# The first expert's weights loaded later, their high halves made before the hand-over, one low half ahead of the index

## What was changed

The request for the first expert's weights moves from SyncE's step 32 to its step 37 (`BATCH + 1 + LAG["peaked"]`). ScalarE makes the two high halves at the end of its attention part, after the last scores; in their old place stands a one-column Gelu. VectorE makes the low half of `w1` ahead of the index, and that of `w2` once the rows of the first expert have been gathered.

```diff
--- before.py
+++ after.py
@@ -408,9 +408,9 @@
                         step(Step(sp, SP_FIRST + j, i, kept_values))
                 for r in range(BATCH, BATCH + 3 + LAG["output"]):
                     step(Step(sp, r, None, {}))
-                    if r == BATCH:
-
-                        kept_rows = BATCH - 2 - LAG["output"]
+                    if r == BATCH + 1 + LAG["peaked"]:
+
+                        kept_rows = BATCH - 1 + LAG["peaked"] - LAG["output"]
                         sp.wait_ge(S["xn2"], 2 * WEIGHT // D)
                         for b in range(NB):
                             sp.wait_ge(s_kept[b], 16 * len(range(b, kept_rows, NB)))
@@ -606,6 +606,10 @@
                     values(st, 1, turn[0], "values")
 
                 pipeline(act, step)
+                act.wait_ge(S[f"score{CHUNKS - 1}"], BATCH)
+                for layer, (arrived, high) in enumerate(((s_w1_in[0], "w1h"), (s_w2_in[0], "w2h"))):
+                    act.wait_ge(arrived, 32)
+                    nc.scalar.activation(first_part(2 * layer), first_raw(layer), ACT.Copy).then_inc(T[high], 1)
 
             @block.vector
             def _(dve):
@@ -1241,9 +1245,8 @@
                         if f == 4:
                             rows_high(x)
 
-                for layer, (arrived, high) in enumerate(((s_w1_in[0], "w1h"), (s_w2_in[0], "w2h"))):
-                    act.wait_ge(arrived, 32)
-                    nc.scalar.activation(first_part(2 * layer), first_raw(layer), ACT.Copy).then_inc(T[high], 1)
+                nc.scalar.activation(hidden[0][:, 0:1], eps[:], ACT.Gelu)
+                act.drain()
                 rows_high(Expert(act, -1, None, {}))
                 experts(act, step)
 
@@ -1327,10 +1330,14 @@
                         if f == 7:
                             weight_low(x, w2_raw, w2_h, w2_l, 1, "w2h", "w2l")
 
-                index_of(Expert(dve, -1, None, {}), 1)
-                for layer, (high, low) in enumerate((("w1h", "w1l"), ("w2h", "w2l"))):
+                def first_low(layer, high, low):
                     dve.wait_ge(T[high], 1)
                     nc.vector.tensor_tensor(first_part(2 * layer + 1), first_raw(layer), first_part(2 * layer).bitcast(F32), ALU.subtract).then_inc(T[low], 1)
+
+                first_low(0, "w1h", "w1l")
+                index_of(Expert(dve, -1, None, {}), 1)
+                dve.wait_ge(s_rows_in[0], 16 * RT)
+                first_low(1, "w2h", "w2l")
                 start = Expert(dve, -1, None, {})
                 rows_low(start)
                 experts(dve, step)
```

## The program it belongs to

```python
x = x + attention(layernorm(x), ctx, ctx, Wq, bq, Wk, bk, Wv, bv, Wo, bo)   # x (32, 100, 256), ctx (32, 361, 256), 16 heads
x = x + ffn(layernorm(x), router_w, router_b, w1, b1, w2, b2)               # 3200 tokens
...
# ffn: top 2 of 16 experts for each token, capacity 500 rows an expert
h = gelu(einsum('ecd,edf->ecf', packed, w1) + b1[:, None, :])               # w1 (16, 256, 1024)
expert_out = einsum('ecf,efd->ecd', h, w2) + b2[:, None, :]                 # w2 (16, 1024, 256)
out = (gathered * gate_weight).reshape(tokens, 2, 256).sum(axis=1)
```

## Where the time went without the edit

| what | before |
| --- | --- |
| median time | 1060.82 us |
| profiled execution: time, span, mean granted clock | 1061.15 us, 1059.2 us, 0.95 |
| busy share of TensorE, VectorE, ScalarE, GpSimd | 88%, 63%, 56%, 60% |
| TensorE busy of 15 us, clock: 500 to 515 / 515 to 530 / 530 to 545 / 545 to 560 us | 14.16, 1.00 / 11.81, 1.00 / 10.64, 0.77 / 14.65, 1.00 |
| `q_stack<-neg_max_t`, issue to landing, us: 505 to 523 / 523 to 541 | 2.0 / 8.7 |
| last ScalarE instruction of the attention part, start | 632.15 us |
| first GpSimd instruction after the barrier, start | 641.87 us |
| `held<-held` L1361 on GpSimd, ns, least / median / most of 16 | 188 / 190 / 2062 |
| gather `rows_in` L1363 on GpSimd, ns, least / median / most of 64 | 1207 / 1252 / 3096 |
| first Gelu's table load on ScalarE (L1235) | 1.28 us at 664.04 us |

### Profiler output for the unedited kernel

The page is one execution under the profiler, slowest core; times in us unless marked ns, Lnnn a source line. Parts: engine busy times, 40 slices in busy tenths (PEclk is TensorE's granted clock), DMA queues, the critical chain, the costliest instruction groups (busy, mean ns, idle before and its releaser), DMA issues. The chain is left out here.

```text
span 1059.2 us, 25020 instructions
## 1 busy us (share of the span) xinstructions
PE 930.4 (88%) x8740; PEld 825.0 (78%) x8740; DVE 668.1 (63%) x1695; ACT 593.4 (56%) x1316; POOL 635.0 (60%) x704
## 2 busy tenths in 40 slices
PE   2659999999999999999889851899999999999993
PEld 1558888888888888888777730799988999998993
DVE  3435877787787878777656632465666666656651
ACT  1437676767677676767654521455555555555551
POOL 4834666667666666667642335256665777666645
PEclk9889999999999999999988865899999999999997
DMA  4455566566665666656644003155555655665533
GB/s 118 124 143 137 139 134 153 128 152 141 140 149 133 149 136 148 137 144 148 165 112 99 18 17 110 35 133 153 137 132 127 157 139 130 151 152 128 132 65 39
DMA packets 120044, 131.98 MB, mean 125 GB/s; under 512 B 47634, under 2 KB 101573, under 8 KB 120002
## 3 DMA queue, kind: packets, MB, share of 16 engines
q1 hardware_dynamic: 79036, 110.89, 41.3%
q0 software_dynamic: 37312, 17.19, 10.1%
q10 hardware_dynamic: 3654, 3.34, 1.1%
HBM read 60.30 MB, written 15.37 MB: 71 GB/s over the span
## 5 line engine op out<-in xcount | busy, mean ns | idle before, releaser
L642 DVE TENSOR_REDUCE neg_max<-peak_ps 100x1 f32<-100x362 f32 x512 | 259.5, 527 | 131.8 <-PE peak_ps L846 128.2
L533 ACT ACTIVATE probs<-score_ps 120x400 f32<-120x400 f32 (+1 forms) x384 | 190.4, 507 | 102.2 <-PE score_ps L826 99.6
L846 PE MATMUL peak_ps<-k_all,q_stack 96*100 96x362 f32 x512 | 183.3, 365 | 6.5 <-DVE neg_max L642 5.2
L826 PE MATMUL score_ps<-q_stack,k_all 128*120 128x200 f32 (+1 forms) x768 | 158.7, 290 | 25.9 <-DMA q_stack<-neg_max_t 25.3
L1235 ACT ACTIVATE hidden<-hid_ps,b_sb 128x500 f32<-128x500 f32 x128 | 86.7, 678 | 161.4 <-PE hid_ps L1174 144.8
L826 PEld LDWEIGHTS score_ps<-q_stack,k_all 128*120 128x120 f32 (+1 forms) x768 | 122.6, 187 | 53.0 <-issue 30.5
L1351 POOL DMA_INDIRECT out_x<-rows_out,token x64 | 140.5, 2195 | 18.9 <-issue 18.9
L1312 DVE TENSOR_TENSOR hid_l<-hidden,hid_h 128x500 fp32r<-128x500 f32 x128 | 86.0, 672 | 37.8 <-ACT hid_h L1237 37.6
L1363 POOL DMA_INDIRECT rows_in<-token_rows,index x64 | 92.2, 1440 | 18.4 <-issue 18.4
L846 PEld LDWEIGHTS peak_ps<-k_all,q_stack 96*100 96x100 f32 x512 | 86.3, 170 | 13.9 <-DVE neg_max L642 12.1
L1190 PE MATMUL out_ps<-k_all,hid_h 128*125 128x256 f32 x512 | 94.2, 282 | 2.5 <-DVE hid_l L1312 2.5
(11 more groups left out here) (146 smaller groups left out, 2102.2 us busy)
## 6 DMA issues: line engine op xcount, KB each, us to landing
x_all<-in_w SPq DMA_DIRECT2D x16, 1024.0 KB
w_raw<-in_w SPq DMA_DIRECT2D x16, 1024.0 KB, 5.1
q_stack<-q_hl SPq DMA_DIRECT2D x256, 50.0 KB, 3.3
ctx_in<-in_ctx_t SPq DMA_DIRECT2D x32, 362.0 KB, 6.1
k_all<-k_h SPq DMA_DIRECT2D x128, 90.5 KB, 3.0
k_all<-k_l SPq DMA_DIRECT2D x128, 90.5 KB, 2.5
k_all<-k_all SPq DMA_DIRECT2D x64, 181.0 KB, 2.6
q_stack<-q_stack SPq DMA_DIRECT2D x64, 100.0 KB, 2.1
```

The lines of the kernel that those rows point to most:

```text
L533: nc.scalar.activation(probs[u % RING][0:n, :], score_ps[u % 2][0:n, 0:4 * TOK], ACT.Exp).then_inc(S[f"exp{u}"], 1)
L642: nc.vector.tensor_reduce(neg_max[b][:, h:h + 1], peak_bank(b, h + (h > 1))[0:TOK, 0:KEYS_EVEN], AXIS_X, ALU.max, negate=True).then_inc(S[ ...
L826: last = mm(score_ps[u % 2][0:n, at:at + 2 * TOK], k_stack[b][:, p, t, k0:k0 + n], q_stack[b][:, p, t, :, :].rearrange("p e t -> p (e t)") ...
L846: mm(peak_bank(b, h + (h > 1))[0:TOK, 0:KEYS_EVEN], q_stack[b][0:PART_ROWS, p, t, e, :], k_stack[b][0:PART_ROWS, p, t, :], start=True, sto ...
```

## Expected

The prediction took the kernel as bound by TensorE, idle at two places the change touches: 1060.8 - 8.4 - 3.4 = 1049.0 us. Allowing for some loss in later steps waiting for DMA, it said 1049.5 us, range 1045 to 1055.

## Measured

Faster: a run takes 1.0% less time than it did.

The kernel became 1.05% faster: 1049.93 us median of six runs (1045.88 to 1052.46) against 1061.32 us (1056.8 to 1063.93) in six runs of the kernel before taken along with it. The ratio is 0.9895, with a 95% interval of 0.9873 to 0.9916.

A forecast was written before the change was run, and what follows sets the result against it.

The forecast's parts named there:

- 8.4 us in the attention part: Attention part: TensorE's 7.15 us wait for the row of maxima and 1.3 us of slow matmuls go and don't return.
- 3.4 us at the hand-over: Behind the barrier: with VectorE idle beside GpSimd's addition and first gather, 1.5 + 1.9 us go before the first rows.
- 1.3 us of slow matmuls: Attention part, after TensorE's wait: granted clock 0.77, first matmuls take twice their later time, put at 1.3 us more.
- The disturbance: Behind the barrier: VectorE's low halves and GpSimd disturb each other; addition 2.06 us against 0.19, first gather 3.10 against 1.22.
- The table load: Behind the barrier: taking 1.28 us out of ScalarE's way gains nothing, as TensorE waits 2.77 us for the second gather.
- the low half of `w2`: Begun when the first rows land: takes 2.24 us, delays their low halves by some 0.5 us, costs nothing.
- The high halves: End of attention part: 3.7 us on ScalarE fit between its last instruction at 632.15 us and the barrier at 641.87.
- The way to a slower kernel: Late load delays last row's transfers by 7 us, Gelu reloads (1.28 us), low half adds 2.24 us: 1064 us; slower 0.03.

## Looking back

### Why the prediction came out right, and where it was wrong

The prediction said 1049.5 us, and 1049.9 were measured. It named two gains, 8.4 us in the attention part and 3.4 us at the hand-over from there to the experts, behind the barrier. The first is there and more; the second isn't.

**The cause of the gain.** Two megabytes of weights were asked for in the attention part on the DMA queue that also carries, right behind them, the 6 KB of row maxima that TensorE's next scores need. The maxima landed after 8.7 us, and TensorE waited 7.15 us. With nothing changed but the place of that request, the kernel took 1048.96 us (ratio 0.990, 0.9863 to 0.9937), a gain as large as the whole change's; the maxima then land 1.7 us after their issue and TensorE doesn't wait. With only one of the two megabytes left there the maxima landed after 4.6 us and the wait was 2.25 us. The Trainium skill, on the page "DMA: Bandwidth & Descriptors", section "Queues, rings and completion order", says that each DMA engine takes the descriptors of one ring in the order of the ring; the 8.7 us with two megabytes ahead, 4.6 with one and 1.7 without agree.

**The size of it.** 7.15 us of wait and 1.3 us of slow matmuls were forecast, 8.4 together. The pipeline step with the wait measured 9.0 us shorter (22.64 to 13.62 us). Of these, 1.9 us are slower matmuls (TensorE busy 15.32 and 13.44 us): behind its 7.15 us of idling the granted clock was 0.50, 1.2 GHz, from 534 to 537 us, and 1.00 from 538 us on. This term of the forecast was right, and too small by 0.6 us. Moved to where nothing that TensorE needs is behind it, the load cost nothing: it landed in 5.1 us and no matmul waited for it.

**The step that failed** is that 3.4 us would go from the way to the first rows once VectorE no longer disturbs GpSimd. The disturbance was read rightly: with the low halves put back behind the index, and all else as changed, GpSimd's small addition takes 2.06 us and not 0.19, and the first gather 3.10 and not 1.26. The Trainium skill, on the page "SBUF — State Buffer", section "Who interferes with whom", states that a VectorE instruction with two inputs in SBUF contends with a GpSimd instruction that reads SBUF, and that whoever comes second is blocked; the trace of before agrees: the addition, begun 0.28 us into the first low half, ended at 646.83 us, and that half, begun at 644.49 us and 2.28 us long, at 646.77 us. The first gather, too, ended 1.14 us behind the second half (650.11 and 648.97 us), and an undisturbed one takes 1.22 us. But the issue of the gathers isn't what the rows wait for. The second expert's two megabytes are asked for in the same microsecond as the first gather and fill the DMA engines for some 8 us (276, 367, 340 and 236 GB/s in the four stretches of 2 us from 630 us on). Gathers issued 3.2 us earlier run into them, and the rows are turned 5.87 us behind the last gather instruction where it was 3.04. When that load was held back until the rows had landed, it was 2.98 us. Counted from the request for those weights, GpSimd's last gather instruction ended 9.8 us later in the kernel before and 6.5 us later in the changed one, but the first rows were turned 12.8 and 12.4 us later. So of 3.4 us there were 0.7 at the first rows. The forecast counted an engine's instructions and took the landing for a constant.

**The table load** was said to gain nothing, and the low half of `w2` to cost nothing, since TensorE waits for the second expert's rows anyway. The wait bore that out: ScalarE's first Gelu comes 1.10 us sooner behind the first rows (6.53 and 7.63 us), the rows' own low halves 0.43 us later, and TensorE's wait for the second expert's rows grew from 2.77 to 4.85 us. But those rows weren't a fixed mark. They hang on GpSimd: its store of zero rows is issued 0.9 us after the first rows have landed, before and after the change, and the second gather waits for that store. From then on, GpSimd's small addition and four gathers took 8.45 to 9.02 us from start to end in the three kernels with the early table load and the second expert's weights at their old place, against 7.67 to 7.88 us in the three without it. The second expert's rows came 21.24 to 21.74 us behind the first ones there, and 20.28 to 20.54 us without it. With the earlier Gelu VectorE's subtractions fall at other times beside those gathers (the first one of that stretch begins 9.36 to 9.70 us behind the first rows, and 10.63 to 10.64 without it). With the second expert's weights held back as well, the second gathers began 3.4 us later and took 7.56 us again. That the overlap is the reason was not tested by itself; the loss of about 1 us was measured in all three, and it is more than the 0.7 us gained ahead of it.

**The high halves** fitted where they were said to: ScalarE ended them at 620.41 us, GpSimd its last scatter at 623.16 us, and the barrier opened at 626.21 us.

**The way to a slower kernel** that was named didn't come. The late load held nothing back: from VectorE's last statistics of the attention part to the barrier it was 15.46 us before and 15.44 after the change. No second table load followed the early one. The low half of `w2` put 0.43 us, not 2.24, on the way. The forecast's 1064 us for this case is also too high by its own terms: it is about 1060.8 + 1.28 + 2.24, which gives up the 3.4 us of the hand-over and all of the 8.4 us as well.

**Why the sum was right all the same.** The attention part of the two profiled executions differs by 15.7 us, not 9. About 1 us is there before the weights are asked for, 4.1 us come two pipeline steps later, and 1.6 us in the last steps. Two steps later TensorE's granted clock was 0.50 from 572 to 582 us in the trace of before, behind a wait of 1.8 us for the next maxima; in the trace of the changed kernel, with a wait of 1.3 us at that place, it stayed at 1.00. That step took 17.65 to 19.91 us in the six other profiled executions, with and without the moved load, and 15.83 us in that of the changed kernel alone. One of the six, at 19.68 us, is a kernel with the very same attention part, so 4 us there can come by luck, and the two profiles don't show them as the change's. In the other direction the experts took 5.7 us more, from first to last rows, in the profile of the changed kernel.

With the changed hand-over alone, and the load asked for at its old place, the kernel took 1063.36 us and was slower by 0.35% (ratio 1.0008 to 1.0062); a gain of 3.4 us lies outside that interval. Beside the moved load, the hand-over's share is the difference of 1049.93 and 1048.96 us, and can't be told from nothing. The load's share is about 11.6 us by the medians when it is moved alone (the interval, 6.7 to 14.5 us, holds the 8.4 us forecast). With the changed hand-over in both kernels it is larger: the ratios 0.9895 and 1.0035 give 0.986, some 11 to 18 us by an estimate from their intervals. So the term of the load came out about 3 us too small and that of the hand-over 3 us or more too large, and the fit of the sum is luck in that measure.

**What stays open** is why the experts take longer with the changed hand-over. From the second expert's rows to the last's, 329.69 to 330.65 us were profiled in the four kernels whose low halves lie together behind the index, and 332.65 to 334.33 in the three where they are split around it. That is fourteen experts, of 23.1 to 24.6 us each in the two kernels, before and after the change. In those of 24 us or more, from the third expert on, VectorE begins the high half of the next `w1` 17.7 us or more behind the rows (16.2 to 16.8 us in those of 23.1 us), since it waits longer for that `w1` to land, and TensorE then waits up to 1.1 us for the low half of a hidden tile. What the hand-over changes in that was not isolated, and with one profile for each kernel it may be chance. Nor do the step's 9 us explain all of the load's 11 or more: the rest isn't settled beyond the spread of single runs (1052 to 1065 us in 17 of 18 runs of the kernel before on one chip, 1068 us in the other).

### What to carry to other kernels

A large prefetch on the queue that also carries small transfers with a waiting reader costs the reader as much of their delay as its other work doesn't cover: look for what is issued right behind it, and put it where nothing behind it is awaited. When a stage is made earlier, ask what else is in flight at that moment, and measure landings, not only issues. A total that fits isn't a proof of its terms: run each part of a change alone.

### What the runs showed of the hardware

- A second megabyte ahead of a 6 KB transfer on the same queue added 4.9 us to the wait for it (2.25 to 7.15 us); the transfer itself took 1.7, 4.6 and 8.7 us from issue to landing behind none, one and two megabytes.
- At one place of the attention part TensorE waited 1.30 to 1.85 us in all seven profiled executions. In six the granted clock was then 0.50 for some 3 to 10 us; in the seventh, that with the wait of 1.30 us, it stayed at 1.00. Two kernels that are the same up to the barrier took 15.83 and 19.68 us for that step.
- While VectorE ran subtractions of 128x2048 with both inputs in SBUF, a GpSimd addition of 125x1 took 2.06 us and not 0.19, and the issue of a gather 3.10 us and not 1.22.
- A GpSimd gather of 500 rows of 1 KB took 3.0 us from the end of its last instruction to the use of its rows with the DMA engines nearly free, and 5.9 us with two megabytes of weights in flight.
